# Attention and FFN block: the rotary projections in other slots, the row's normalisation in one place, its buffer shared

## The chip, the cores and the metric

The kernel runs on one core of a Trainium2 chip. Time is device microseconds (us) of the execution. The kernel before takes 1390.95 us, the median of three runs (1386.91 to 1391.23).

## The reference

The input `x` has 8 rows of 512 tokens and 256 channels. Each row is normalised, goes through attention and through a feed-forward part, and both results are added to `x`.

```python
xn = _layernorm(x)
x = x + attn(xn, Wq, Wk, Wv, Wo) + ffn(xn, ...)
# attn: 32 query heads, 8 key/value heads of 64, rotary embedding of q and k,
#   scores = q k^T / 8, allowed where j <= i and i - j < 128, softmax, times v, times Wo
# ffn: Walsh-Hadamard transform (sign, 256), x @ W_up.T and x @ W_gate.T (1024), silu(gate) * up,
#   Walsh-Hadamard transform (sign, 1024), x @ W_down.T
```

## The kernel before

The weights of the feed-forward part get their Hadamard transform once. Every large product is then made of three matmuls of a high and a low part (`three`, L898 to L900), so a 128x512 projection of 256 channels is a block of six matmuls on TensorE (PE), and a pass of two output tiles of `wo` is a block of twelve.

The loop runs over the 8 rows (b). Each row has two stages.

The FFN stage takes eight hidden tiles j (`gate` and `up` blocks, then `down(j - 2)`), in the four steps n of `HIDDEN_AFTER`. In steps 1 and 2 the two blocks of query projection `q1` and `q2` stand between `gate` and `up` (the `alternate` lines at L1077 to L1087). At the end come two value blocks (v0, v1).

The attention stage has 35 slots n (0 to 34). A unit n is one key/value head group g = n // 4 and one tile of 128 query tokens i = n % 4. What happens to unit n:

- PE: `scores(n)` in slot n (S, 16 small matmuls where i is 0, else 24).
- VectorE (DVE): `fold(n)`, a predicated copy (L822 or L827) and the maximum (L829).
- ScalarE (ACT): `exps(n)`, four exponentials with their sums (L596).
- DVE: `inverse_sum(n)`, the reciprocal of the sums (L834), in slot n + 1. If slot n + 1 is odd (`early`), it stands before `fold(n + 1)`, else behind it.
- GpSimd (POOL): `normalise(n)` (L488).
- PE: `transposes(n)` in slot n + 2 (TR), ACT: `t_copy(n)`, POOL: `mask(n)` (L496), and in an even slot n + 4 or n + 3 PE's two `values_mixed` (O), ACT's `o_copy` and DVE's `o_low`.

Between the transposes and the values of a slot, PE runs that slot's fillers: the remaining projections of queries and keys (`ROPE_SLOTS`, two blocks each, at the two slots given), the value blocks, the `wo` passes (slots 7, 11, 15, ... and 9, 13, 17, ...) and, in slot `X_SLOT` = 24, the eight transposes of the next row's normalised input (`x`). The projections of `k0` and `q0` in slots 26 to 32 are the next row's. After both blocks of a projection DVE has multiplied them with cosine and sine into `prod` (`products`, L712, two instructions of 1.2 us), and POOL makes `qy` or `ky` of it (`rotate`, L464 and L466), ahead of its `mask` in the loop step behind the second slot. From there SP's DMAs spread it into `q_stack` and `k_stack`.

All fillers and FFN blocks share the two banks of `PROJ` in turn, by the list `USES`: a block waits until the block two places earlier in that list has been read (`bank`, `has_read`). Each engine runs its own instructions in program order and waits at semaphores; nothing is reordered. SP's queue too is in order: weights of the ring (`load_wq`, `load_wo`), the stacks, the next row's input, the output.

In row 0 the weights `wq` and `wo` are split into high and low parts on the way: `wq_high` / `wo_high` on ACT behind `exps(n)`, and `wq_low` / `wo_low` on DVE in the same slot, at the slots of `WQ_SPLIT_SLOT` and `WO_SPLIT_SLOT`. From row 1 on they come ready from DRAM.

DVE's `row_normalised` (L695) writes the next row's `xn` in four pieces, one in each of slots 20 to 23.

## Time and profile before

| | |
|---|---|
| median of 3 runs | 1390.95 us (1386.91 to 1391.23) |
| the profiled execution | 1390.95 us, its span 1389.2 us |
| PE (matmul) | 1332.2 us busy, 96% |
| DVE | 900.5 us, 65% |
| ACT | 754.5 us, 54% |
| POOL | 682.5 us, 49% |

The span is the time from the first to the last instruction; 1.75 us of the execution lie around it. Matmuls overlap one another in the records, so the step from one block's start to the next one's start is what a block costs, and a stall shows as a longer step with the idle time in brackets.

### The profile page before, as it was taken

What the parts mean: (1) busy time and instruction counts of PE and PEld (TensorE: products, weight loads), DVE (VectorE), ACT (ScalarE), POOL (GpSimd) and SP (SyncE); (2) the same over time, 40 slices, a digit from 0 to 9 for tenths busy, and PEclk for the clock granted to TensorE, in tenths of its full rate; (3) what the DMA queues carried; (4) which work ended last, traced back from release to release, by engine and by line L of the source; (5) the groups of instructions that cost most, each with busy time, mean ns of one, the idle gap of its engine ahead of it and who ended that gap; (6) DMA issues with size and microseconds to landing.
All of it is one profiled execution on the core that took longest, in us unless ns stands there. A gap on an engine that the chain in (4) does not pass through costs nothing.

```text
span 1389.2 us, 34054 instructions
## 1 busy us (share of the span) xinstructions
PE 1332.2 (96%) x12776; PEld 1037.0 (75%) x12776; DVE 900.5 (65%) x1496; ACT 754.5 (54%) x2685; POOL 682.5 (49%) x719
## 2 busy tenths in 40 slices
PE   6798888999999999999999999999999999999998
PEld 3586666877778777777778777787777877777776
DVE  6657774477755777457764677547775577745775
ACT  2346664266733666256662666526663366624665
POOL 5226553266541766236652465426654176623664
PEclk9899999999999999999999999999999999999999
DMA  6214441424322342323414144142432234231332
GB/s 236 67 63 134 125 124 54 138 74 116 103 86 82 97 125 87 112 69 100 132 58 142 49 111 132 32 137 76 123 95 91 77 101 122 85 114 54 100 102 60
DMA packets 71554, 138.35 MB, mean 100 GB/s; under 512 B 15328, under 2 KB 29152, under 8 KB 71136
## 3 DMA queue, kind: packets, MB, share of 16 engines
q1 hardware_dynamic: 70400, 135.46, 33.7%
q8 instruction: 102, 1.67, 0.5%
q10 hardware_dynamic: 992, 0.73, 0.2%
q14 instruction: 60, 0.49, 0.1%
HBM read 73.21 MB, written 12.58 MB: 62 GB/s over the span
## 4 chain that ended last, share of the span: by engine, by line
PE 79%; DVE 7%; POOL 5%; ACT 5%; issue 3%; DMA 1%; SPq 0%; DVEq 0%; POOLq 0%
PE PROJ L898 14%; PE PROJ L899 13%; PE PROJ L900 13%; PE O L1072 13%; PE S L1042 11%; PE TR L1053 8%; ACT e_sb L596 2%; POOL e_sb L488 2%; PE S L898 2%; PE S L899 2%; PE S L900 2%; DVE S L822 1%; DVE negmax L829 1%; POOL p_cur L496 1%; PE S L982 1%
## 5 line engine op out<-in xcount | busy, mean ns | idle before, releaser
L596 ACT ACTIVATE e_sb<-S,negmax 128x128 f32<-128x128 f32 x1024 | 362.4, 369 | 127.4 <-DVE negmax L829 126.4
L488 POOL TENSOR_TENSOR e_sb<-e_sb,rinv 128x512 f32<-128x512 f32 x256 | 266.0, 1039 | 287.9 <-DVE rinv L834 262.6
L712 DVE TENSOR_TENSOR prod<-PROJ,rope_sb 128x1024 f32<-128x1024 f32 x160 | 195.5, 1222 | 86.4 <-PE PROJ L900 85.3
L1042 PEld LDWEIGHTS S<-k_stack,q_stack 64*64 64x64 f32 x5632 | 171.3, 133 | 72.0 <-issue 39.0
L822 DVE COPY_PREDICATED S<-diagonal_key,S 128x512 f32<-128x512 int8 x192 | 133.1, 693 | 124.4 <-PE S L1042 124.0
L1042 PE MATMUL S<-k_stack,q_stack 64*64 64x64 f32 (+2 forms) x5632 | 213.2, 275 | 0.0
L596 ACT ACTIVATION_READ_ACCUMULATOR e_sb<-S,negmax 128x1 f32 x1024 | 211.7, 207 | 0.0
L606 ACT ACTIVATE pt_sb<-TR 128x512 f32<-128x512 f32 x256 | 153.7, 600 | 91.1 <-PE TR L1053 87.9
L496 POOL TENSOR_SCALAR_AFFINE_SELECT p_cur<-pt_sb 128x512 f32<-128x512 f32 x256 | 163.2, 638 | 51.9 <-ACT pt_sb L606 46.6
L1053 PE MATMUL TR<-ident,e_sb 128*128 128x128 f32 x1024 | 167.6, 286 | 21.1 <-POOL e_sb L488 16.4
L829 DVE TENSOR_REDUCE negmax<-S 128x4 f32<-128x512 f32 x256 | 177.0, 691 | 8.8
L464 POOL TENSOR_TENSOR qy<-prod 128x512 f32<-128x512 f32 x64 | 82.2, 1284 | 199.8 <-DVE prod L712 199.7
L591 ACT ACTIVATE staging_rest<-PROJ 128x512 f32<-128x512 f32 x64 | 38.3, 598 | 236.0 <-PE PROJ L900 236.0
L898 PE MATMUL PROJ<-wo_ring,o_hi 128*128 128x256 f32 x512 | 152.9, 299 | 2.1 <-DVE xt_lo L668 2.1
L1053 PEld LDWEIGHTS TR<-ident,e_sb 128*128 128x128 f32 x1024 | 108.0, 141 | 48.8 <-POOL e_sb L488 26.9
L807 DVE TENSOR_TENSOR p_cur<-PROJ,staging_rest 128x512 f32<-128x512 f32 x64 | 44.3, 692 | 154.4 <-PE PROJ L900 153.8
L899 PE MATMUL PROJ<-wo_ring,o_hi 128*128 128x256 f32 x512 | 143.3, 280 | 0.0
L900 PE MATMUL PROJ<-wo_ring,o_lo 128*128 128x256 f32 x512 | 143.1, 280 | 0.0
L1072 PE MATMUL O<-pt_sb,v_sb 128*64 128x256 f32 x768 | 120.1, 391 | 9.0 <-POOL p_cur L496 7.3
L611 ACT ACTIVATE o_hi<-O 128x512 fp32r<-128x512 f32 x128 | 76.9, 600 | 84.5 <-PE O L1072 84.3
L1072 PE MATMUL O<-p_cur,v_step 128*64 128x256 f32 x768 | 116.0, 380 | 0.0
L898 PE MATMUL PROJ<-xt_hi,wq_ring 128*128 128x512 f32 x256 | 111.8, 437 | 2.9 <-DVE prod L712 1.9
(96 smaller groups left out, 2609.4 us busy)
## 6 DMA issues: line engine op xcount, KB each, us to landing
q_stack<-qy SPq DMA_DIRECT2D x512, 64.0 KB, 2.0
wq_ring<-wq_split_d SPq DMA_DIRECT2D x56, 512.0 KB, 3.5
wo_ring<-wo_split_d SPq DMA_DIRECT2D x56, 512.0 KB, 3.3
k_stack<-ky SPq DMA_DIRECT2D x256, 64.0 KB, 2.1
x_in<-x SPq DMA_DIRECT2D x8, 512.0 KB, 4.1
wq_split_d<-wq_ring SPq DMA_DIRECT2D x8, 512.0 KB, 3.7
wo_split_d<-wo_ring SPq DMA_DIRECT2D x8, 512.0 KB, 3.6
out<-acc SPq DMA_DIRECT2D x8, 512.0 KB, 4.9
```

The source lines that it names most:

```text
L488: nc.gpsimd.tensor_tensor(e, e, r, ALU.mult).then_inc(norm_done, 1)
L496: nc.gpsimd.affine_select(out=p_cur[:, n % 4, :, :], in_=pt_sb[:, n % 4, :, :], compare_op=ALU.is_ge, fill=0.0, base=0, pattern=[[0, REP], ...
L596: last = nc.scalar.activation(e_sb[:, n % 2, r, :], s_heads(n, 1)[:, r, :], ACT.Exp, bias=negmax[:, n % 2, r:r + 1], accum_out=rowsum[:, n ...
L606: nc.scalar.activation(pt_sb[:, n % 4, :, :], TR[:, :, :], ACT.Copy).then_inc(t_copied, 1)
L712: nc.vector.tensor_tensor(prod[:, 2 * part:2 * part + 2, :], both, rope_sb[:, :, :], ALU.mult).then_inc(prod_done, 1)
L829: nc.vector.tensor_reduce(negmax[:, n % 2, :], own, axis=AX.X, op=ALU.max, negate=True).then_inc(max_done, 1)
L898: nc.tensor.matmul(dst, lhs[0], rhs[0], start=first, stop=False)
L899: nc.tensor.matmul(dst, lhs[0], rhs[1], start=False, stop=False)
L900: return nc.tensor.matmul(dst, lhs[1], rhs[0], start=False, stop=last)
L1042: last = nc.tensor.matmul(dst[:, at:at + (blocks - 1) * step + 1:step, :], q_stack[rows, g % 2, slot, i * P + a * HP:i * P + (a + 1) * HP] ...
L1053: last = nc.tensor.transpose(TR[:, r, :], e_sb[:, n % 2, r, :], ident[:, :])
L1072: last = nc.tensor.matmul(O[odd * D:(odd + 1) * D, :].rearrange("p (m s q) -> p m s q", m=2, s=2)[:, :, n % 2, :], v[:, g * D:(g + 1) * D] ...
```

## The change

- `q2` leaves the FFN stage and is projected in slots 0 and 1. The two blocks of a projection stand in neighbouring slots, so that an odd slot can hold a projection block and a `wo` block (7, 11, 13, 17, 21, 27, 31), and some even slots hold no filler (12, 16, 20, 24, 26, 30, also 6). Value blocks 2 and 3 stand in slots 2 and 3.
- `early` is true where n % 4 is 2 or 3, no longer in the odd slots.
- `xn` is no buffer of its own: it lies on the first half of `prod`. The four pieces are written together in slot 24, behind a wait on `rotated` for the row's last projection, and the transposes `x` stand in slot 25, behind that slot's `wo` block.
- POOL copies `x_in` to `acc` before it rotates `q1`; `value_step` 2 and 3 stand in its steps 3 and 4.
- SP's order: `load_wq(b, 2)` ahead of `stack_k(0)`, the next row's input ahead of `stack_k(1)`, and in the loop over n the saves and loads of `wq` ahead of those of `wo`.
- In row 0 `wq` 4 is split in slot 5 (before 2) and `wq` 6 in slot 12 (before 13), where `wo` 2 is split too.

```diff
--- before.py
+++ after.py
@@ -69,12 +69,13 @@
 
     LAST_SLOT = STEPS + 2
 
-    ROPE_SLOTS = {("q", 3, 0): (0, 2), ("q", 4, 0): (4, 6), ("k", 1, 0): (8, 10), ("q", 5, 0): (12, 14),
-                  ("q", 6, 0): (16, 18), ("q", 7, 0): (20, 22), ("k", 0, NEXT): (26, 28), ("q", 0, NEXT): (30, 32)}
-    X_SLOT = 24
+    ROPE_SLOTS = {("q", 2, 0): (0, 1), ("q", 3, 0): (4, 5), ("q", 4, 0): (7, 8), ("k", 1, 0): (10, 11),
+                  ("q", 5, 0): (13, 14), ("q", 6, 0): (17, 18), ("q", 7, 0): (21, 22), ("k", 0, NEXT): (27, 28),
+                  ("q", 0, NEXT): (31, 32)}
+    NORM_SLOT = 24
 
     WQ_SPLIT_IN_FFN = {1: 2, 3: 3}
-    WQ_SPLIT_SLOT = {2: 4, 9: 5, 13: 6, 18: 7}
+    WQ_SPLIT_SLOT = {5: 4, 9: 5, 12: 6, 18: 7}
     WO_SPLIT_SLOT = {2: 0, 3: 1, **{4 * g + 4: g for g in range(2, NKV)}}
 
     def rope_jobs(b, n, stage):
@@ -85,15 +86,15 @@
     def fillers(b, n):
 
         found = []
-        if n in (1, 3):
-            found.append(("v", b, 0, 2 + n // 2))
+        if 2 <= n < TT:
+            found.append(("v", b, 0, n))
         for part in range(2):
             found += [(kind, row, m, part) for kind, m, row in rope_jobs(b, n, part)]
         if n >= TT + 3 and n % TT == 3:
             found.append(("wo", b, n // TT - 1, 0))
         if n >= 2 * TT + 1 and n % TT == 1:
             found.append(("wo", b, n // TT - 2, 1))
-        if n == X_SLOT and b + 1 < BATCH:
+        if n == NORM_SLOT + 1 and b + 1 < BATCH:
             found += [("x", b + 1, 0, c) for c in range(CT)]
         return found
 
@@ -103,7 +104,7 @@
     for b in range(BATCH):
         for n in range(4):
             for j in HIDDEN_AFTER[n]:
-                if n in (1, 2) and j == HIDDEN_AFTER[n][0]:
+                if n == 1 and j == HIDDEN_AFTER[n][0]:
                     USES += [("q", b, n, 0), ("gate", b, j, 0), ("q", b, n, 1), ("up", b, j, 0)]
                 else:
                     USES += [("gate", b, j, 0), ("up", b, j, 0)]
@@ -187,11 +188,11 @@
         e_sb = sb("e_sb", [P, 2, REP, P])
         pt_sb = sb("pt_sb", [P, 4, REP, P])
         p_cur = sb("p_cur", [P, 4, REP, P])
-        xn = sb("xn", [P, TT, C])
         scale_d_b = sb("scale_d_b", [P, C])
         had = sb("had", [P, 2, P])
         o_p = [sb(f"o_{s}", [P, REP // 2, T], f32r) for s in ("hi", "lo")]
 
+        xn = prod[:, 0:2, :].rearrange("p a (t c) -> p (a t) c", c=C)
         silu_sb = staging_rest[:, 0:T]
         h_sb = [p_cur[:, n, :, :].rearrange("p r q -> p (r q)") for n in range(2)]
         down_stage = pt_sb[:, :, :, :].rearrange("p a r q -> p (a r q)")
@@ -377,21 +378,20 @@
                                          qy[HALF * r:HALF * (r + 1), n % 2, part, :]
                                          ).then_inc(q_stacked[n % 2], 16)
 
+                load_wq(b, 2)
                 stack_k(0)
-                load_wq(b, 2)
                 stack_q(0)
                 load_wq(b, 3)
                 stack_q(1)
-                stack_k(1)
                 if b + 1 < BATCH:
                     wait_apart(sp, "sp", acc_init, b + 1)
                     sp.dma_start(x_in[:, :, :], x[b + 1, :, :].rearrange("(t p) c -> p t c", p=P)
                                  ).then_inc(x_loaded, 16)
-                for m in (4, 5):
-                    if not b:
-                        save_wq(m - 2)
-                    load_wq(b, m)
-
+
+                stack_k(1)
+                if not b:
+                    save_wq(2)
+                load_wq(b, 4)
                 for n in range(2, NKV):
 
                     order = (stack_q, stack_k) if n == KV_PER_TILE else (stack_k, stack_q)
@@ -400,19 +400,16 @@
                     if not b and n == 2:
                         save_wo(0)
                         save_wo(1)
-                        save_wq(4)
-                    if n == 2:
-                        load_wq(b, 6)
+                    if not b and 2 <= n <= 6:
+                        save_wq(n + 1)
+                    if 2 <= n <= 4:
+                        load_wq(b, n + 3)
+                    if 5 <= n <= 6 and b + 1 < BATCH:
+                        load_wq(b + 1, n - 5)
                     if n >= 3:
                         if not b and n >= 5:
                             save_wo(n - 3)
                         load_wo(b, n - 1)
-                    if not b and n >= 3 and n <= 5:
-                        save_wq(n + 2)
-                    if n == 4:
-                        load_wq(b, 7)
-                    if 5 <= n <= 6 and b + 1 < BATCH:
-                        load_wq(b + 1, n - 5)
 
                 if not b:
                     save_wo(5)
@@ -505,12 +502,11 @@
 
                 if not b:
                     rotate(b, "q", 0)
-                rotate(b, "q", 1)
                 pool.wait_ge(x_loaded, b * 16 + 16)
 
                 wait_apart(pool, "pool", out_stored, b * 16 + 16)
                 nc.gpsimd.tensor_copy(acc[:, :, :], x_in[:, :, :]).then_inc(acc_init, 1)
-                rotate(b, "q", 2)
+                rotate(b, "q", 1)
                 for n in range(STEPS + 2):
                     if 1 <= n <= STEPS:
                         normalise(n - 1)
@@ -518,8 +514,8 @@
                         rotate(row, kind, m)
                     if n >= 2:
                         mask(n - 2)
-                    if n in (0, 2, 4):
-                        value_step(1 + n // 2)
+                    if n in (0, 3, 4):
+                        value_step(max(n - 1, 1))
 
         @block.scalar
         def _(act):
@@ -690,10 +686,11 @@
                 dve.wait_ge(std_done, row + 1)
                 nc.vector.reciprocal(rstd[:, :], std[:, :]).then_inc(rstd_done, 1)
 
-            def row_normalised(row, t):
+            def row_normalised(row):
                 dve.wait_ge(rstd_done, row + 1)
-                nc.vector.tensor_scalar(xn[:, t, :], x_in[:, t, :], moments[:, t, 0:1], rstd[:, t:t + 1],
-                                        ALU.subtract, ALU.mult).then_inc(xn_done, 1)
+                for t in range(TT):
+                    nc.vector.tensor_scalar(xn[:, t, :], x_in[:, t, :], moments[:, t, 0:1], rstd[:, t:t + 1],
+                                            ALU.subtract, ALU.mult).then_inc(xn_done, 1)
 
             def x_low(row, c):
                 bank, _ = place("x", row, 0, c)
@@ -741,8 +738,7 @@
 
             row_stats(0)
             row_rstd(0)
-            for t in range(TT):
-                row_normalised(0, t)
+            row_normalised(0)
             dve.wait_ge(w_hi, 1)
             low(wk_p[1][:, :, :], kv_stage[:, 0, :, :], wk_p[0][:, :, :]).then_inc(w_lo, 1)
             for c in range(CT):
@@ -845,7 +841,7 @@
                     for n in range(FT // 2):
                         wd_low(n)
                 for n in range(1, 4):
-                    if n in (1, 2):
+                    if n == 1:
                         products(b, "q", n, 0)
                         products(b, "q", n, 1)
                     js = HIDDEN_AFTER[n]
@@ -863,7 +859,7 @@
                 dve.wait_ge(ffn_added, b + 1)
 
                 for n in range(LAST_SLOT + 1):
-                    early = n % 2
+                    early = n % 4 in (2, 3)
                     if 1 <= n <= STEPS and early:
                         inverse_sum(n - 1)
                     if n < STEPS:
@@ -878,8 +874,10 @@
                         wo_low(WO_SPLIT_SLOT[n])
                     if n == 1 and b + 1 < BATCH:
                         row_rstd(b + 1)
-                    if X_SLOT - TT <= n < X_SLOT and b + 1 < BATCH:
-                        row_normalised(b + 1, n - X_SLOT + TT)
+                    if n == NORM_SLOT and b + 1 < BATCH:
+
+                        dve.wait_ge(rotated, (b * JOBS + JOBS) * 2)
+                        row_normalised(b + 1)
                     for kind, row, m, part in fillers(b, n):
                         if kind == "wo":
                             wo_add(row, m, part)
@@ -1077,7 +1075,7 @@
                 for n in range(4):
                     for j in HIDDEN_AFTER[n]:
 
-                        alternate = n in (1, 2) and j == HIDDEN_AFTER[n][0]
+                        alternate = n == 1 and j == HIDDEN_AFTER[n][0]
                         for part, name in enumerate(("gate", "up")):
                             if alternate:
                                 project(b, "q", n, part)
```

Lines of the changed kernel have numbers of their own (its L818, L825, L830, L709 are L822, L829, L834, L712 of before). DVE in row 0, slots 28 and 29 and the start of 30. `S` and `negmax` rows are `fold`, `rinv` the reciprocal, `prod` the products, `o_lo` and `acc` the attention output's low part and the `wo` sum. Before:

```order
L827 COPY_PREDICATED S<-later_key,masked 128x4x128
L829 TENSOR_REDUCE negmax<-S 128x4
L834 RECIPROCAL rinv<-rowsum 128x4
L712 TENSOR_TENSOR prod<-PROJ,rope_sb 128x1024
L834 RECIPROCAL rinv<-rowsum 128x4
L822 COPY_PREDICATED S<-diagonal_key,S 128x4x128
L829 TENSOR_REDUCE negmax<-S 128x4
L668 TENSOR_TENSOR o_lo<-O,o_hi 128x2x256
L739 TENSOR_TENSOR acc<-PROJ,acc 128x512
L822 COPY_PREDICATED S<-diagonal_key,S 128x4x128
```

After:

```order
L823 COPY_PREDICATED S<-later_key,masked 128x4x128
L825 TENSOR_REDUCE negmax<-S 128x4
L830 RECIPROCAL rinv<-rowsum 128x4
L709 TENSOR_TENSOR prod<-PROJ,rope_sb 128x1024
L818 COPY_PREDICATED S<-diagonal_key,S 128x4x128
L825 TENSOR_REDUCE negmax<-S 128x4
L830 RECIPROCAL rinv<-rowsum 128x4
L664 TENSOR_TENSOR o_lo<-O,o_hi 128x2x256
L736 TENSOR_TENSOR acc<-PROJ,acc 128x512
L830 RECIPROCAL rinv<-rowsum 128x4
L818 COPY_PREDICATED S<-diagonal_key,S 128x4x128
```

The reciprocal of unit 28 stood ahead of `fold(29)`; now it stands behind it. The reciprocal of unit 29 now stands ahead of `fold(30)`.

POOL at the same place (units 28 and 29, the rotation of the next row's `k0`). `e_sb` rows are `normalise`, `ky` rows the rotation, `p_cur` rows `mask`. Before:

```order
L488 TENSOR_TENSOR e_sb<-e_sb,rinv 128x512
L464 TENSOR_TENSOR ky<-prod 128x512
L466 TENSOR_TENSOR ky<-prod 128x512
L496 AFFINE_SELECT p_cur<-pt_sb 128x512
L488 TENSOR_TENSOR e_sb<-e_sb,rinv 128x512
```

After:

```order
L485 TENSOR_TENSOR e_sb<-e_sb,rinv 128x512
L461 TENSOR_TENSOR ky<-prod 128x512
L463 TENSOR_TENSOR ky<-prod 128x512
L493 AFFINE_SELECT p_cur<-pt_sb 128x512
L485 TENSOR_TENSOR e_sb<-e_sb,rinv 128x512
```

The order is the same; what feeds its first row and what waits for its fourth (PE's values in slot 30, now without a filler ahead of them) is not.

PE at the `x` transposes, from the last two matmuls of the `wo` block before them (before: in slot 23, then slot 24) :

```order
L899 MATMUL PROJ<-wo_ring,o_hi 128x256
L900 MATMUL PROJ<-wo_ring,o_lo 128x256
L1042 MATMUL S<-k_stack,q_stack 64x64 x2
L1042 MATMUL S<-k_stack,q_stack 64x128 x2
L1042 MATMUL S<-k_stack,q_stack 64x64 x2
L1042 MATMUL S<-k_stack,q_stack 64x128 x2
L1053 MATMUL TR<-ident,e_sb 128x128 x4
L929 MATMUL PROJ<-ident,xn 128x128 x8
L1072 MATMUL O<-p_cur,v_sb 64x2x128 x2
```

After (slot 25, then the scores of slot 26):

```order
L896 MATMUL PROJ<-wo_ring,o_hi 128x256
L897 MATMUL PROJ<-wo_ring,o_hi 128x256
L898 MATMUL PROJ<-wo_ring,o_lo 128x256
L927 MATMUL PROJ<-ident,prod 128x128 x8
L1040 MATMUL S<-k_stack,q_stack 64x2x64 x2
L1040 MATMUL S<-k_stack,q_stack 64x192 x2
L1040 MATMUL S<-k_stack,q_stack 64x64 x2
L1040 MATMUL S<-k_stack,q_stack 64x2x64 x2
```

The eight transposes moved from behind a slot's own scores to directly behind a `wo` block, and the values of that slot no longer follow them.

## Rows read from the trace of the kernel before

**Rows 1.** The page: span and TensorE's busy time, share, instructions.

```profile
span 1389.2 us, 34054 instructions
PE 1332.2 (96%) x12776; PEld 1037.0 (75%) x12776; DVE 900.5 (65%) x1496; ACT 754.5 (54%) x2685; POOL 682.5 (49%) x719
```

**Rows 2.** Windows: us, busy time and instructions of each engine, clock, DMA.

```profile
564.30:610.30 46.00, 45.94 (x254) 38.76 (x252) 20.90 (x33) 13.11 (x22) 6.96 (x5) 1.00 0.37 109
610.30:635.20 24.90, 23.54 (x277) 17.23 (x276) 17.77 (x30) 16.54 (x69) 18.41 (x19) 1.00 0.27 78
635.20:729.00 93.80, 93.05 (x1065) 71.59 (x1064) 69.25 (x119) 62.55 (x243) 57.61 (x65) 1.00 0.35 96
95.00:232.40 137.40, 120.30 (x1341) 90.39 (x1340) 93.56 (x160) 84.37 (x322) 76.28 (x83) 0.98 0.36 108
```

**Rows 3.** Timeline, PE in slots 2 and 3 (row 3): start, us, what [idle].

```profile
614.92 0.89 PE L1042 MATMUL S<-k_stack,q_stack 64*64 64x128 f32 x24
...
615.74 0.66 PE L1053 MATMUL TR<-ident,e_sb 128*128 128x128 f32 x4
...
617.73 0.89 PE L1042 MATMUL S<-k_stack,q_stack 64*64 64x128 f32 x24
...
618.77 0.66 PE L1053 MATMUL TR<-ident,e_sb 128*128 128x128 f32 x4 [0.16 <-POOL e_sb L488]
```

**Rows 4.** Timeline, DVE, ACT and POOL in slots 0 to 3 of row 3.

```profile
613.93 0.21 ACT L596 ACTIVATION_READ_ACCUMULATOR e_sb<-S,negmax 128x1 f32 x1
...
615.03 0.60 ACT L583 ACTIVATE v_sb<-PROJ 128x512 f32<-128x512 f32 x1 [0.88 <-PE PROJ L900]
...
615.99 0.69 DVE L822 COPY_PREDICATED S<-diagonal_key,S 128x512 f32<-128x512 int8 x1 [0.19 <-PE S L1042]
...
617.33 0.17 DVE L834 RECIPROCAL rinv<-rowsum 128x4 f32<-128x4 f32 x1
...
617.67 1.04 POOL L488 TENSOR_TENSOR e_sb<-e_sb,rinv 128x512 f32<-128x512 f32 x1 [2.10 <-DVE rinv L834]
```

**Rows 5.** Timeline, PE in slots 24 and 25 of row 7.

```profile
1352.42 0.66 PE L1053 MATMUL TR<-ident,e_sb 128*128 128x128 f32 x4
...
1353.00 0.65 PE L1072 MATMUL O<-p_cur,v_sb 128*64 128x256 f32 x4
...
1354.45 0.89 PE L1042 MATMUL S<-k_stack,q_stack 64*64 64x128 f32 x24
...
1355.49 0.66 PE L1053 MATMUL TR<-ident,e_sb 128*128 128x128 f32 x4 [0.16 <-POOL e_sb L488]
```

**Rows 6.** Timeline, POOL and PE in slots 29 and 30 of row 3.

```profile
710.73 1.04 POOL L488 TENSOR_TENSOR e_sb<-e_sb,rinv 128x512 f32<-128x512 f32 x1
...
714.14 0.66 PE L1053 MATMUL TR<-ident,e_sb 128*128 128x128 f32 x4
...
714.21 0.63 POOL L496 TENSOR_SCALAR_AFFINE_SELECT p_cur<-pt_sb 128x512 f32<-128x512 f32 x1
...
716.14 0.65 PE L1072 MATMUL O<-pt_sb,v_sb 128*64 128x256 f32 x4
...
717.06 0.60 PE L1072 MATMUL O<-pt_sb,v_sb 128*64 128x256 f32 x4
```

**Rows 7.** Timeline, PE and its weight load in FFN step 1 of row 3.

```profile
572.85 0.40 PE L898 MATMUL PROJ<-xt_hi,wq_ring 128*128 128x512 f32 x1
...
574.26 0.39 PE L898 MATMUL PROJ<-xt_hi,wgu_hi 128*128 128x512 f32 x1
...
575.81 0.19 PEld L898 LDWEIGHTS PROJ<-xt_hi,wq_ring 128*128 128x128 f32 x1 [0.43 <-DVE prod L712]
```

**Rows 8.** Timeline, DVE adds a `wo` block, FFN step 0.

```profile
573.05 0.69 DVE L739 TENSOR_TENSOR acc<-PROJ,acc 128x512 f32<-128x512 f32 x1
```

**Rows 9.** Waits of the whole run: total us, times, longest.

```profile
PE PROJ L898 <- DVE wq_ring L671: 0.8, 1, 0.8
```

**Rows 10.** Source L695: min/median/max ns.

```profile
L695 DVE TENSOR_SCALAR xn<-x_in,moments,rstd x32: 382/404/432, 7.7 to 1187.3; 128x256 f32<-128x256 f32 x32
```


## The prediction

> **What bounds the kernel now.** I read the page first: TensorE (PE) is busy for 1332.2 of 1389.2 us [rows 1]. That does not say how much of it is waiting inside overlapping matmuls, so I read busy time by stage in the steady rows, and then the timeline from one PE block's start to the next. One steady row takes 164.7 us: 46.0 in the FFN stage, 24.9 in slots 0 to 7, 93.8 in slots 8 to 34 [rows 2]. In the FFN stage PE idles 0.06 us, in the last stretch 0.75 (93.80 less 93.05), and only in slots 0 to 7 it idles 1.36. So in rows 1 to 7 PE's own issue is the limit, nearly without a gap, and a reordering can win there at most about 2 us a row; it can lose as soon as some slot is too short for what must arrive in it. Row 0's attention (95.0 to 232.4) takes 137.4 us where later rows take 118.7: PE idles 17.1 us there, because the weights are split on the way. No matmul is added or removed by the change: q2's two blocks of 1.40 us leave the FFN stage and enter the slots.
>
> **The rule that sets everything.** Unit n's scores reach its transposes by fold, exponentials, reciprocal, normalise. If the reciprocal of unit n stands behind `fold(n + 1)`, then transposes n cannot start before: end of scores n + 1, 0.25 us to the fold's start, 1.34 until the reciprocal starts, 0.34 to normalise, 1.04 for it, 0.06 to PE. In slot 2 scores end at 615.74, the fold starts at 615.99, the reciprocal at 617.33, normalise at 617.67, the transposes at 618.77: 3.03 us [rows 3, 4]. PE has four transposes and a projection (615.74 to 617.73, 1.99) and the next scores (614.92 to 615.74, 0.82) to do in that time, 2.81, and waits 0.22. The last row of the input shows the same in a slot that has no filler [rows 5]: from the transposes (1352.42) to the next scores (1354.45) 2.03, the scores 0.82, so 2.85 of cover; the next transposes start at 1355.49, 0.22 after the scores' end. Before, late reciprocals stood in even slots, whose values (1.45 or 1.88 us) and filler gave over 3.4 us of cover nearly everywhere. After, they stand in slots 4, 5, 8, 9, 12, 13, ...: among them are slots with a `wo` block and no values (9, 29; a `wo` block is as long as a projection, cover 2.81) and slots with values and no filler (12, 16, 20, 24; cover 2.85). Slots 4, 8 and 28 have a filler and values, slots 13, 17, 21 two fillers and slot 25 one and the `x` transposes; they have at least 3.4 and cost nothing.
>
> **The sum for rows 1 to 6, each.**
> - FFN stage: one of two places where PE waits for the products of the first query block goes. 574.26 to 575.81 is 1.55 where the block before took 1.41 (from 572.85), and the profile names DVE's products for the gap [rows 7]; the block behind a wait starts 0.1 slower: -0.25.
> - Late reciprocals in slots 9, 12, 16, 20, 24, 29: six times 0.22, +1.3.
> - Slot 30. POOL rotates `k0` in three steps: normalise 28, rotation 2.5, mask 27 (710.73 to 711.77; then until 714.21; mask done 714.84) [rows 6]: 3.1 us from the end of normalise to the end of mask. Values 27 need that mask. Before, PE came to them at 717.06, 2.2 us after it was ready, since a query block stood ahead (transposes 28 at 714.14, values from 716.14). Now normalise 28 ends just ahead of PE's transposes 28 (late reciprocal of slot 29), and the way to values 27 is only 0.58 (1352.42 to 1353.00 [rows 5]) + 0.92 (716.14 to 717.06) = 1.5 us. The wait is 3.1 + 0.05 - 0.06 - 1.5 = 1.6; I take +1.5. The same happens in slot 10 (rotation of q4), where a key block covers most of it: 1.99 + 0.92 = 2.9 against 3.1, +0.15. At the rotations behind slots 14, 18 and 22 the reciprocal is early, normalise is 2.5 us sooner, and I price nothing.
> - The `x` transposes in slot 25. The second four use the bank of the `wo` block directly before, two places earlier in the list, so they wait until DVE has added it. That addition starts 0.2 after the block's end (PE went on at 572.85 [rows 7], DVE starts at 573.05) and takes 0.69 [rows 8]; the first four transposes cover some 0.4 (the 1.99 above less a projection behind a change of shape). So at least 0.2 + 0.69 + 0.05 - 0.4 = 0.5; DVE has its fold and `o_low` ahead, 0.1 more: +0.6. The four `xn` pieces, 0.40 us each [rows 10] and a little overlapped, are 1.3 us of DVE in slot 24 instead of one in each of four slots. They start 1.77 after scores 24 end, are done at 3.1, and fold 25 could start at 3.1: no cost. The wait on `rotated` is over by then: POOL ends the rotation of q7 some 7.1 us after scores 22, DVE arrives at 9.1.
> - Slots 0 to 7. Here I walked the chain by the durations of rows 3 and 4, with scores 0 at 0. The exponentials of unit 0 end at 3.83 (613.93 + 0.21), and the reciprocal followed at once. Now fold 1 goes first, on DVE from 3.5 (when the products of q2, 1.2 us, are out) to 4.9, then the reciprocal; normalise 0 ends at 6.24 and transposes 0 start at 6.30, not 5.44: 0.86 wait. ACT's copy of value block 2, now in slot 2, stands ahead of its copy of transposes 0 and waits for PE's block (as it did at 615.03 in slot 1 [rows 4]): that makes transposes 1 wait 0.4 and, by the same copy of block 3, transposes 2 wait 0.65; slot 5's late reciprocal adds 0.2. Sum 2.15 against 1.77 that stood there; slot 8 starts at 26.76, of which 1.40 is the added block, against 24.90 [rows 2]: +0.46.
>
> Together -0.25 + 1.3 + 1.65 + 0.6 + 0.46 = 3.8 a row, 22.6 for six. Row 7 has no next row: -0.25 + 0.46 + 0.15 + six late reciprocals (9, 12, 16, 20, 25, 29) = +1.7.
>
> **Row 0.** The FFN stage gains 1.1: the 0.25 and the wait of 0.8 for the split weights of q2 [rows 9], which are no longer asked for so early. In the slots, DVE waits at each split for ACT, which comes to it only behind its exponentials, and PE's 17.1 us of idle time [rows 2] lie there. I walked the chain in the same way, roughly. In slots 2 to 6 the q4 split has moved on and q2 gives slack: about -1.3. In slots 12 to 24 two splits share slot 12, and the slots without filler (16, 20) have the mask of rotated q5 and q6 late as well: about +1.4 net. Slots 24 to 31 have the `xn` pieces behind a split and slot 30's mask: about +3.3. With -1.1 that makes +2.3; I take +2. Its bounds: -17, if every wait of the stage went, and +9, if the waits grew by half.
>
> SP's order costs nothing that I can see. q2 is rotated later (some 10 us into the stage, before the end of the FFN stage), but its stack was held back until scores 3 anyway and is needed in slot 8, at 26.8. The `wo` loads now stand behind a wait for the products of q5, q6, q7 (slots 14, 18, 22) and are used in slots 19, 23, 27, two or more slots after they land. If that cover were gone, PE would wait for a load at a `wo` block.
>
> Sum: 1390.95 + 22.6 + 1.7 + 2 = 1417.3. The profiled execution took 1390.95 us, which is the median, so nothing is to be shifted. **Forecast 1417 us.**
>
> **A rule against it.** The `xn` pieces now run beside normalise 23. One takes 382 to 432 ns, over all 32, which POOL's work overlaps in part [rows 10]: 0.05 us between the shortest and the longest, so I price nothing. The Trainium skill (SBUF — State Buffer, "SBUF: two separate sides") has a rule that speaks against the change: a VectorE instruction in a two-port mode and a GpSimd instruction shut each other out for a whole instruction. The trace shows no such wait for these pieces; what it would cost here is rival 5.
>
> **Rivals.**
> 1. Only the reciprocals, the `x` wait and the front cost; slot 30's mask wait is hidden, because normalise 28 comes sooner than I think. For it: before, mask 27 was ready 2.2 us early. Against: 3.1 us of POOL do not fit into 1.53. It takes 1.5 off six rows, 9 us: 1408. Chance 0.20.
> 2. The new wait on `rotated` is late: POOL's rotation of q7 (2.5 us) ends after DVE arrives in slot 24, and fold 25 slips by up to 2.4. For it: DVE's `prod` may not be overwritten earlier. Against: 2 us of slack by my walk. 7 rows by 2.4: 1434. Chance 0.12.
> 3. The other side: faster. Odd and even slots become more equal (4.69 and 2.82 before; 4.22 and 2.64 or 3.29 after), and row 0's waits, which lie where a split meets a short slot, go: -17 at most. It wins if row 0 loses its waits and rows 1 to 7 cost under 2.4 each; at 1.1 each the time is 1391 - 17 + 8 = 1382. Against: splits now meet slots of 2.64, and nothing in the walk of the later rows halves. Chance 0.08.
> 4. The change only moves waits about: what slot 30 and the reciprocals cost, slots 0 to 7 and row 0 give back, within 4 us of 1391. Chance 0.05.
> 5. POOL's normalise 23 (1.04 us) and the `xn` pieces exclude one another: one of them is 1.0 late, seven times, +7: 1424. Against: rows 10. Chance 0.05.
>
> The forecast's own case gets 0.50, with 1409 to 1427 as its own range (a fifth of the terms of rows 1 to 7 either way, row 0 off by 5). The range that should hold the time 8 times in 10 is 1400 to 1435: it takes in rivals 1, 2 and 5. A change of under 0.3% (4 us) can't be told from none here. Slower by more: 0.87, same 0.05, faster 0.08.
>
> **What would show it.** In rows 1 to 6 of the profile after: PE waits of 1.5 us on `p_cur` in slot 30 (values), 0.2 on `e_sb` at transposes 8, 11, 15, 19, 23, 28, and 0.5 to 0.7 on `acc` inside the eight `x` transposes; a row near 168.5 us instead of 164.7. Wrong if slot 30 has no such wait, if DVE idles in slot 24 for POOL, or if row 0's attention is shorter than 137.4 + 2.8.

## The result, and the profile after

The changed kernel takes 1424.8 us (median of four, 1423.8 to 1425.8) against 1389.7 before (now four runs): a ratio of 1.0256 (95% interval 1.0243 to 1.0271), 35 us slower. The forecast was 1417, with 1400 to 1435 for the range and 0.87 for slower. The direction and the range held. 8 of the 35 us were not foreseen; by the sums below they are row 0's, since two misses inside the other rows nearly cancel. Executions of the kernel before fall into two groups, in the series beside e9 eight at 1386.3 to 1387.9 us (granted clock 0.994) and seven at 1390.3 to 1390.9 (0.990 or 0.991), so a difference of 3 us or less between two kernels is read from the lengths of their stages and not from the totals.

The page and the windows after, for the stretches of [rows 1, 2]: FFN stage of row 3, its slots 0 to 7, its slots 8 to 34, all slots of row 0.

```profile
span 1424.1 us, 34061 instructions
PE 1339.1 (94%) x12776; PEld 1043.0 (73%) x12776; DVE 904.1 (63%) x1496; ACT 752.2 (53%) x2685; POOL 677.3 (48%) x719
580.74:624.01 43.27, 42.86 (x243) 36.55 (x241) 18.54 (x31) 13.10 (x22) 3.99 (x3) 1.00 0.38 108
624.01:650.86 26.85, 24.79 (x284) 18.45 (x284) 18.85 (x31) 17.83 (x75) 19.51 (x20) 1.00 0.29 78
650.86:749.94 99.08, 95.46 (x1071) 73.03 (x1070) 71.42 (x119) 60.90 (x235) 58.83 (x65) 1.00 0.32 93
91.30:242.70 151.40, 130.41 (x1353) 97.45 (x1352) 97.16 (x162) 84.83 (x322) 79.13 (x85) 0.93 0.34 101
```

The same matmuls are issued (x12776), and PE's busy time hardly grew; what grew is the time between blocks. Row 3's FFN stage after, 43.3 us, is 0.3 longer than that of the rows beside it (42.9). In slots 8 to 34 PE idled 0.75 us before and idles 3.6 now (99.08 less 95.46). Row 0's slots went from 137.4 to 151.4, of which 2.8 is q2, and its granted clock from 0.98 to 0.93.

From the start of one PE block to that of another, in the two traces (us):

| stage | predicted | measured |
|---|---|---|
| FFN of row 0, beyond the 2.8 of q2 that left it | -1.1 | -0.95 |
| slots of row 0, beyond that 2.8 | +3.4 | +11.2 |
| rows 1 to 6, FFN stage to FFN stage | +22.6 | +22.9 |
| row 7 | +1.7 | +1.7 |
| sum | +26.6 | +34.9 |

Inside a steady row (+4.2, predicted +3.8) the waits stand where they were named. First slot 30, PE and POOL of row 3, to be held against [rows 6]: values 27 wait for the mask, the mask for the rotation.

```profile
733.06 1.04 POOL L485 TENSOR_TENSOR e_sb<-e_sb,rinv 128x512 f32<-128x512 f32 x1 [2.21 <-DVE rinv L830]
...
734.06 1.27 POOL L461 TENSOR_TENSOR ky<-prod 128x512 f32<-128x512 f32 x1
...
734.15 0.66 PE L1051 MATMUL TR<-ident,e_sb 128*128 128x128 f32 x4 [0.15 <-POOL e_sb L485]
...
735.28 1.26 POOL L463 TENSOR_TENSOR ky<-prod 128x512 f32<-128x512 f32 x1
...
736.50 0.63 POOL L493 TENSOR_SCALAR_AFFINE_SELECT p_cur<-pt_sb 128x512 f32<-128x512 f32 x1
...
737.19 0.65 PE L1070 MATMUL O<-pt_sb,v_sb 128*64 128x256 f32 x4 [1.37 <-POOL p_cur L493]
```

The reader is to see three POOL instructions back to back behind a normalise that waited for DVE's reciprocal, and transposes 28 with the 0.15 in brackets that a late reciprocal leaves (0.22 from block start to block start). Then slots 24 and 25 of the same row, where the x transposes stand:

```profile
713.12 2.41 DVE L692 TENSOR_SCALAR prod<-x_in,moments,rstd 128x256 f32<-128x256 f32 x4
...
713.39 1.04 POOL L485 TENSOR_TENSOR e_sb<-e_sb,rinv 128x512 f32<-128x512 f32 x1 [1.56 <-DVE rinv L830]
...
714.38 0.69 POOL L493 TENSOR_SCALAR_AFFINE_SELECT p_cur<-pt_sb 128x512 f32<-128x512 f32 x1
...
715.46 0.68 DVE L818 COPY_PREDICATED S<-diagonal_key,S 128x512 f32<-128x512 int8 x1
...
716.39 0.60 PE L927 MATMUL PROJ<-ident,prod 128*128 128x128 f32 x4
...
717.44 0.68 DVE L736 TENSOR_TENSOR acc<-PROJ,acc 128x512 f32<-128x512 f32 x1
```

Four pieces of 0.40 us took 2.41 us instead of 1.3; the fold behind them starts at 715.46, and the addition that frees the bank starts at 717.44, 1.05 after the `wo` block's end (716.39), where the prediction had 0.2. The x block lasts 2.37 us instead of 0.97: 1.40, where I had 0.6.

### The profile page after: what moved, and what is told of

Read it like the earlier page. It is cut to its first block and busy times, and to the rows that moved or that the text cites. A ratio compares the mean times of both kernels' runs of the same rounds, so it can differ in the third digit from the quotient of the medians.

```text
span 1424.1 us, 34061 instructions
## 1 busy us (share of the span) xinstructions
PE 1339.1 (94%) x12776; PEld 1043.0 (73%) x12776; DVE 904.1 (63%) x1496; ACT 752.2 (53%) x2685; POOL 677.3 (48%) x719
## 5 line engine op out<-in xcount | busy, mean ns | idle before, releaser
L709 DVE TENSOR_TENSOR prod<-PROJ,rope_sb 128x1024 f32<-128x1024 f32 x160 | 195.0, 1219 | 58.6 <-PE PROJ L898 49.7
L1040 PE MATMUL S<-k_stack,q_stack 64*64 64x128 f32 (+2 forms) x5632 | 214.7, 276 | 0.0
L818 DVE COPY_PREDICATED S<-diagonal_key,S 128x512 f32<-128x512 int8 x192 | 132.9, 692 | 116.1 <-PE S L1040 115.1
L825 DVE TENSOR_REDUCE negmax<-S 128x4 f32<-128x512 f32 x256 | 176.9, 691 | 8.8
L896 PE MATMUL PROJ<-wo_ring,o_hi 128*128 128x256 f32 x512 | 148.1, 289 | 0.0
L897 PE MATMUL PROJ<-wo_ring,o_hi 128*128 128x256 f32 x512 | 143.1, 280 | 0.0
L500 POOL TENSOR_TENSOR v_step<-v_sb 128x512 f32<-128x512 f32 x24 | 30.9, 1289 | 199.8 <-ACT v_sb L579 199.8
```

Source lines behind the costliest of these rows:

```text
L709: nc.vector.tensor_tensor(prod[:, 2 * part:2 * part + 2, :], both, rope_sb[:, :, :], ALU.mult).then_inc(prod_done, 1)
L825: nc.vector.tensor_reduce(negmax[:, n % 2, :], own, axis=AX.X, op=ALU.max, negate=True).then_inc(max_done, 1)
L896: nc.tensor.matmul(dst, lhs[0], rhs[0], start=first, stop=False)
L897: nc.tensor.matmul(dst, lhs[0], rhs[1], start=False, stop=False)
L1040: last = nc.tensor.matmul(dst[:, at:at + (blocks - 1) * step + 1:step, :], q_stack[rows, g % 2, slot, i * P + a * HP:i * P + (a + 1) * HP] ...
```

## The experiments

The slots column is the length of the slots' stage in a steady row and in row 0 (before 118.7 and 137.4; the change 125.9 and 151.4), in us, from each profile.

| run | edit | us | ratio to before, 95% | slots, steady / row 0 |
|---|---|---|---|---|
| e1 | change, old pattern | 1417.4 | 1.0202 [1.0181, 1.0222] | 124.6 / 151.1 |
| e2 | before, new pattern | 1424.4 | 1.0256 [1.0239, 1.0273] | 122.9 / 145.9 |
| e3 | change, x pieces spread | 1425.5 | 1.0256 [1.0235, 1.0276] | 126.2 / 148.9 |
| e4 | change, x pieces in slot 22 | 1422.6 | 1.0241 [1.0223, 1.0259] | 126.2 / 148.9 |
| e5 | change, wo loads first | 1422.0 | 1.0242 [1.0226, 1.0258] | 125.9 / 147.8 |
| e6 | change, split in slot 13 | 1425.6 | 1.0268 [1.0251, 1.0285] | 125.9 / 151.4 |
| e7 | before, q0 in 31 and 32 | 1385.4 | 0.9973 [0.9961, 0.9984] | 118.0 / 137.9 |
| e8 | e1, e3, e5, e6, x in slot 24 | 1400.3 | 1.0088 [1.0073, 1.0102] | 122.7 / 147.7 |
| e9 | change, slot 29 early | 1411.7 | 1.0168 [1.0146, 1.0190] | 124.1 / 146.9 |
| e10 | e4, x in slot 24 | 1418.5 | 1.0217 [1.0197, 1.0238] | 125.3 / 147.9 |
| e11 | e5, e9, e10 | 1403.5 | 1.0107 [1.0090, 1.0123] | 123.5 / 144.9 |
| e12 | e7, wo splits apart | 1385.6 | 0.9978 [0.9968, 0.9987] | 118.0 / 138.3 |

**The pattern and the slots (e1, e2).**

```
e1 (in the change):  -  early = n % 4 in (2, 3)      +  early = n % 2
e2 (in before):      -  early = n % 2                +  early = n % 4 in (2, 3)
```

> The changed kernel with one line put back: the reciprocal of the unit before stands ahead of the fold in odd slots, as it did, and not in slots 2 and 3 of each four. Theory (cover of a late reciprocal decides): late ones now stand in even slots, of which 6, 12, 16, 20, 26 and 30 have values and no filler, so six or seven waits of 0.22 us at the transposes stay, in other slots than now; what goes is the wait of 1.6 on mask 27 in slot 30, that of 0.2 in slot 10, and about 1 of the 2.1 in slots 0 to 7. That is 2.6 to 2.9 a row: about 1405 us (1402 to 1409), with a V block of slot 30 near 1.9 us and the x block unchanged at 2.4. Rival A (the pattern carries all of the loss): period back at 164.7, 1392. Rival B (the pattern is neutral, the slots carry the loss): 1424.

> The kernel before with the new pattern of reciprocals alone (ahead of the fold in slots 2 and 3 of each four), nothing else. Theory (cover): slot 5 has neither filler nor values, so transposes 4 wait 3.03 - 0.58 - 0.82 = 1.6 us; slots 9, 13, 17, 21, 25, 29 give 0.22 each (1.3, one or two of them more where no filler stands); slot 1 costs about 0.8; slot 30 costs nothing, because a query block stands ahead of its values. About 3.5 a row, 8 rows: 1418 us (1411 to 1424). Rival A (the pattern is neutral by itself): 1390. Rival B (the pattern alone explains the whole loss of the change, 35 us): 1425, but then with the waits of the changed kernel in slot 30 and at the x block.

The pattern alone, on the old slots, costs as much as the whole change, and putting it back takes 7 of the 35 us off. So the two halves don't add: 2.6% for the pattern and 2.0% for the slots, and 2.6% for both. On the new slots, too, the old pattern is the better of the two. In e2 the rule of the cover gave each wait: PE in slots 5 and 6 of row 3.

```profile
641.55 0.88 PE L1042 MATMUL S<-k_stack,q_stack 64*64 64x128 f32 x24
644.00 0.66 PE L1053 MATMUL TR<-ident,e_sb 128*128 128x128 f32 x4 [1.56 <-POOL e_sb L488]
```

From scores to transposes 2.45 instead of 0.82, a wait of 1.63 where 1.6 was expected, and 0.22 for each of the late reciprocals named but that of slot 25, where it was 1.1 (at transposes 24). My expectation of e2 was 6 us short: slot 25, and row 0, which I had priced like the others (its slots grew by 8.5). In e1 it was 12 us short: slots 0 to 7 wait 2.6 (1.06 and 1.49 at transposes 1 and 2) instead of 1.1, 0.54 came up behind the x block, and row 0 gave nothing back. The part that was tested for, slot 30's wait, did go.

**Slot 30's wait (e9).**

```
-  early = n % 4 in (2, 3)
+  early = n % 4 in (2, 3) or n == STEPS - 3
```

> The changed kernel with one reciprocal put early: in slot 29 that of unit 28 stands ahead of the fold, all else as changed. Theory (POOL's order normalise 28, rotation of k0, mask 27 starts 2 us too late because the reciprocal is late): the values in slot 30 lose their wait of 1.59 us and transposes 28 their 0.22; three early slots in a row (29, 30, 31) give back 0.2 to 0.4 at the fold. -1.5 in each of rows 0 to 6, nothing in row 7: -10, 1414. Rival (the rotation itself is what the mask waits for, however early it starts): the wait stays over 1 us, 1422 to 1425.

Steady rows lose exactly the two waits (125.9 to 124.1: 1.8), and row 0 loses 4.5, of which 2.0 lie in slots 12 to 24, ahead of the edit (see the clock, below). POOL's same three instructions, in slots 29 and 30 of row 3 of e9:

```profile
721.48 1.04 POOL L485 TENSOR_TENSOR e_sb<-e_sb,rinv 128x512 f32<-128x512 f32 x1
721.71 0.66 PE L1051 MATMUL TR<-ident,e_sb 128*128 128x128 f32 x4
...
722.47 1.30 POOL L461 TENSOR_TENSOR ky<-prod 128x512 f32<-128x512 f32 x1
...
723.73 1.28 POOL L463 TENSOR_TENSOR ky<-prod 128x512 f32<-128x512 f32 x1
...
724.96 0.63 POOL L493 TENSOR_SCALAR_AFFINE_SELECT p_cur<-pt_sb 128x512 f32<-128x512 f32 x1
...
725.11 0.65 PE L1070 MATMUL O<-pt_sb,v_sb 128*64 128x256 f32 x4
...
726.02 0.60 PE L1070 MATMUL O<-pt_sb,v_sb 128*64 128x256 f32 x4
```

They are as long as before, 1.04, 1.30, 1.28 and 0.63; only their start moved, and the values run through (the last row has no bracket). Rival 1 of the prediction, that this wait is hidden, is out. The 0.2 to 0.4 that I expected three early slots to give back did not come.

**The x pieces and POOL (e3, e4, e10).**

```
e3, e4:  -  xn = prod[:, 0:2, :]...        +  xn = sb("xn", [P, TT, C])
         -  if n == NORM_SLOT ...: dve.wait_ge(rotated, ...), row_normalised(b + 1)
e3:      +  if NORM_SLOT - TT <= n < NORM_SLOT ...: row_normalised(b + 1, [n - NORM_SLOT + TT])
e4:      +  if n == NORM_SLOT - 2 ...: row_normalised(b + 1)      (behind the slot's products)
e10:     e4, and   -  if n == NORM_SLOT + 1 ...     +  if n == NORM_SLOT ...      (x in fillers)
```

> The changed kernel with the normalised x in a buffer of its own and its four pieces one in each of slots 20 to 23, as before; the x transposes stay in slot 25 behind the wo block, and the wait on the rotation goes. Theory A (the pieces in slot 24 are held up by POOL's normalise and mask, fold 25 comes late and with it the addition that the x transposes wait for): the pieces last 0.38 to 0.43 us again, the x block goes from 2.37 to about 1.5 us (wait 0.5 to 0.6 instead of 1.4): -0.8 in each of seven rows, 1419. Theory B (the bank behind the wo block alone is the whole 1.4): x block unchanged, 1425.

> The changed kernel with the normalised x in a buffer of its own and its four pieces in a row in slot 22, behind the products of q7, where POOL's normalise (its reciprocal is early there) runs beside the fold and not beside the pieces. Theory A (POOL beside the pieces is what costs): four pieces in 1.3 to 1.6 us, the x block at about 1.5 us, 1419. Theory B (four pieces in a row are too much for one slot wherever they stand): a new wait of 0.5 us or more at the transposes or wo block of slot 23 in each row, and no gain: 1424 or more.

> The changed kernel with the normalised x in a buffer of its own, its four pieces in a row in slot 22, and the x transposes in slot 24, ahead of its values and with no wo block before them; the pattern stays. Theory (what the x block costs is its place behind the wo block and ahead of ACT's exponentials 25; the pieces' hold-ups by POOL are only how the wait shows): the 0.69 at the x block, the 0.45 at the key block of slot 28 and the 0.22 at transposes 23 go, the 0.73 of slot 22 stays: -1.3 a row in seven rows against the same kernel with x in slot 25 (1422.6): 1413. Rival (the wait moves on once more): within 2 us of 1422.6, with a new wait of 1 us or more in slots 24 to 26.

The pieces' row (min/median/max ns, all 32), in the change, in e3 and in e4:

```profile
L692 DVE TENSOR_SCALAR prod<-x_in,moments,rstd x32: 383/408/1157, 8.0 to 1221.9; 128x256 f32<-128x256 f32 x32
```

```profile
L692 DVE TENSOR_SCALAR xn<-x_in,moments,rstd x32: 382/680/1175, 7.8 to 1216.5; 128x256 f32<-128x256 f32 x32
```

```profile
L692 DVE TENSOR_SCALAR xn<-x_in,moments,rstd x32: 403/407/413, 7.9 to 1213.3; 128x256 f32<-128x256 f32 x32
```

One instruction on one shape takes 0.41 us where POOL is still (e4), and up to 1.18 where it isn't (e3; 1.16 in the change). One piece of the change began at 713.42, just behind the start of normalise 23 (713.39), and ended at 714.57, 0.15 after the end of it (714.42). The row of before [rows 10] could not show this. None of its pieces began more than 0.28 us ahead of the end of a POOL instruction, and those of 0.43 us did just that. In row 3 of before the rotation ended at 693.12 and the piece 0.15 later, at 693.27:

```profile
691.84 1.28 POOL L466 TENSOR_TENSOR qy<-prod 128x512 f32<-128x512 f32 x1
...
692.84 0.43 DVE L695 TENSOR_SCALAR xn<-x_in,moments,rstd 128x256 f32<-128x256 f32 x1
```

In e3, though spread as in the kernel before, they meet POOL at other moments than there, with a median of 0.68 against 0.40 [rows 10].

The mechanism is real, and without it ahead of the x block the time does not come back. In e3 the x block is down to 1.53 us (0.56 of waiting, the 0.6 of the prediction), and the steady row is 0.3 longer. A piece in slot 23 (0.67 us beside the rotation) makes fold 24 late, which is 0.77 at transposes 23 instead of 0.22; and the key block of slot 28 now waits 0.52:

```profile
715.91 0.66 PE L925 MATMUL PROJ<-ident,xn 128*128 128x128 f32 x4 [0.35 <-DVE acc L736]
```

```profile
725.59 0.51 PE L894 MATMUL PROJ<-xt_hi,wk_hi 128*128 128x512 f32 x1 [0.27 <-DVE prod L709]
```

In e4, where no piece is held up, the waits are 0.73 at the values of slot 24, 0.69 at the x block and 0.45 in slot 28. ACT has both x copies about its exponentials 25, and DVE has `x_low` ahead of fold 26. My reading is that as long as the x block follows the `wo` block, this chain loses the same time at one place or another; no run isolates it. e10 moves the block to slot 24, and only then the row gets shorter, by 0.9 against e4 (1.3 expected): those three waits go, and 0.97 comes up at transposes 24. Expectations of 1419 for e3 and e4 and 1413 for e10 were 6, 4 and 5 us too low, each time because a wait was counted as gone that was only passed on.

**Row 0 (e5, e6).**

```
e5:  save_wo / load_wo of each pass placed ahead of its save_wq / load_wq
e6:  -  WQ_SPLIT_SLOT = {5: 4, 9: 5, 12: 6, 18: 7}      +  {5: 4, 9: 5, 13: 6, 18: 7}
```

> The changed kernel with one thing moved in SP's list: within each pass the save and the load of wo stand ahead of the save and the load of wq, so that no wo load waits behind the products of q5, q6 or q7. Nothing changes for PE, DVE, ACT or POOL. Theory (in row 0 the raw wo comes late for its split): load of wo 4 issued near 168 us instead of 176.7, of wo 5 near 185 instead of 194; the waits of 4.7 us in slots 20 and 21 and some 4 of the 7 in slot 25 of row 0 go; its attention stage 151.4 becomes 143 to 146, rows 1 to 7 stay: 1417 to 1419 against 1424.8. Rival (the splits' places on ACT and DVE set row 0, the loads are not last): attention of row 0 within 1 us of 151.4, 1424.

> The changed kernel with the split of wq 6 in slot 13 instead of 12, where wo 2 is split too. Theory (two splits in one slot, and POOL's rotation of k1 and mask beside DVE's halves of them, 1.78 and 1.12 us instead of 0.69, make the 4.0 us of waits in slots 12 to 14 of row 0): those go down to 1 to 1.5, slots 12 to 15 of row 0 take some 16 instead of 18.6, row 0 gains 2.5, 1422. Rival (splits cost the same wherever they stand, since DVE and ACT have no free time in row 0): 1424.8, slots 12 to 15 down and slots 16 to 19 up by the same.

In e5 `wo` 4 is issued at 164.5 instead of 176.7, and the wait in slot 20 that I had put down to it is unchanged. PE in slot 20 of row 0, the change and e5:

```profile
173.40 0.65 PE L1070 MATMUL O<-p_cur,v_sb 128*64 128x256 f32 x4
175.66 1.12 PE L1070 MATMUL O<-pt_sb,v_sb 128*64 128x256 f32 x4 [1.61 <-POOL p_cur L493]
```

```profile
172.38 0.65 PE L1070 MATMUL O<-p_cur,v_sb 128*64 128x256 f32 x4
174.63 1.12 PE L1070 MATMUL O<-pt_sb,v_sb 128*64 128x256 f32 x4 [1.60 <-POOL p_cur L493]
```

The bracket names the releaser: mask 17, which stands behind the rotation of q6 on POOL. So the load is not what ends this wait. e5 still gains 3.6 us in row 0, where 5 to 8 were expected: 1.2 in slots 24 to 27, and 2.3 from slot 28 on, where a stretch of half clock is missing (below). In the total its gain is small against the spread: 1.0242 [1.0226, 1.0258] beside the change's 1.0256 [1.0243, 1.0271]. e6 gains nothing: slots 12 to 15 go from 18.6 to 19.9, slots 16 to 23 from 35.3 to 34.2, slots 24 to 27 from 20.5 to 22.5 and the tail from 31.1 to 28.8. My reading of the double split in slot 12 fell. What sets row 0's waits is therefore open, but for the mask in slot 20.

What the profiles show besides is TensorE's clock. The windows in row 0's slots and just behind them in which the granted clock is 0.50, of the change and of before:

```profile
147.61:151.03 3.42, 3.26 (x10) 2.58 (x10) 2.56 (x5) 1.73 (x8) 2.32 (x4) 0.50 0.25 101
174.92:181.75 6.83, 6.09 (x41) 4.44 (x42) 1.98 (x5) 3.33 (x11) 2.28 (x4) 0.50 0.47 143
202.23:205.64 3.41, 3.41 (x34) 2.62 (x35) 2.00 (x5) 0.70 (x3) 1.35 (x2) 0.50 0.55 193
222.71:229.53 6.82, 5.77 (x44) 3.65 (x39) 2.02 (x5) 2.63 (x11) 4.36 (x5) 0.50 0.31 112
```

```profile
195.92:199.34 3.42, 3.42 (x35) 3.07 (x34) 2.75 (x6) 1.50 (x8) 1.36 (x2) 0.50 0.35 132
230.06:236.88 6.82, 6.33 (x18) 4.25 (x19) 0.00 (x0) 1.19 (x2) 0.44 (x1) 0.50 0.44 142
```

In these windows PE was busy at half clock (1.2 GHz instead of 2.4) for 18.5 us after and 9.8 before. If all of that work took twice as long and none of it was hidden, 9.3 and 4.9 us were lost, 4.4 more in the change. That is an estimate from above. Ahead of row 0's slots it is the other way round, 6.2 us after and 11.1 before, so that the whole run has 24.8 against 20.8. In row 0's slots alone it is 18.5 against 5.3, at most 6.6 of their +11.2.

Two pairs of runs show what one such stretch costs. Up to slot 28 the change and e9 are the same program. Behind the same wait ahead of transposes 12, in slot 14 of row 0, the change is at half clock and e9 is not:

```profile
147.77 1.12 PE L1051 MATMUL TR<-ident,e_sb 128*128 128x128 f32 x4 [2.44 <-POOL e_sb L485]
```

```profile
146.44 0.66 PE L1051 MATMUL TR<-ident,e_sb 128*128 128x128 f32 x4 [2.43 <-POOL e_sb L485]
```

The slot takes 8.7 us in the change and 7.3 in e9: 1.4 us. Before and e7 are the same program up to slot 29. Ahead of transposes 2, in slot 4 of row 0, both wait 2.79; before stays at full clock, and e7 does not (the last line is e7's window):

```profile
108.96 0.66 PE L1053 MATMUL TR<-ident,e_sb 128*128 128x128 f32 x4 [2.79 <-POOL e_sb L488]
```

```profile
108.45 0.66 PE L1053 MATMUL TR<-ident,e_sb 128*128 128x128 f32 x4 [2.79 <-POOL e_sb L488]
```

```profile
109.19:112.60 3.41, 3.41 (x12) 2.02 (x12) 1.98 (x3) 1.85 (x8) 2.73 (x3) 0.50 0.50 121
```

Slots 4 to 7 of row 0 take 18.7 us in both: there PE would have waited anyway, and the stretch cost nothing. So what a stretch of half clock costs depends on whether PE has a wait behind it that takes it up.

In or just behind a PE wait stands each fall of the change in these slots: 2.4 us at transposes 12 (slot 14), 1.6 in slot 20, 3.4 at the x block, 2.1 at transposes 28 (slot 30). A long wait does not always bring a fall: it did not in slot 4 of before, nor behind the 1.56 in rows 1 to 7 of e2. Of before's second stretch 4.4 us lie in the FFN stage of row 1 (48.45 us there, 46.0 in most rows); after, none do, which is why rows 1 to 6 measured +22.9 and not 6 x 4.2 = 25. e6 has only 8.6 us at half clock and is no faster: there waits took the place. How row 0's loss divides between waits and clock is therefore open, with 0 to 6.6 us for the clock.

**A gain that I had not seen (e7, e12).** In the change the values of slot 34 wait 0.34 instead of 0.97.

```
e7:   -  ("q", 0, NEXT): (30, 32)        +  ("q", 0, NEXT): (31, 32)
e12:  e7, and   -  WO_SPLIT_SLOT = {2: 0, 3: 1, ...}     +  {5: 0, 7: 1, ...}
```

> The kernel before with the next row's q0 blocks in slots 31 and 32 instead of 30 and 32, nothing else. Theory (my reading of the only gain of the changed kernel that I had not foreseen: ACT's copy of transposes 31 is held up by the table load, and the query block in slot 31 hides 0.63 of the 0.97 that the values of slot 34 wait): slot 34's wait 0.97 to 0.34, slot 30 loses its cover and gets 0.22 at transposes 28: -0.4 in seven rows, 1386.5 against 1389.7, ratio 0.998. Rival A (values 27 wait in slot 30 as in the changed kernel, 1.6): +0.8 a row, 1395. Rival B (nothing moves): 1389.7.

> The kernel before with q0 in slots 31 and 32, and the splits of wo 0 and wo 1 in slots 5 and 7 instead of 2 and 3, where wo 0 shares slot 2 with wq 4. Row 0 alone is touched. Theory (two splits in one slot hold up the fold behind them): row 0's waits of 2.85, 1.0, 0.55 and 1.35 us in slots 2 to 6 shrink by 2 to 3 us in sum, 1383 against 1385.4. Rival (as with the split moved to slot 13: the waits only move to slots 5 to 9): 1385.4 within 1.

The values' second half in slot 34 of row 3, before and in e7:

```profile
728.00 0.65 PE L1072 MATMUL O<-pt_sb,v_sb 128*64 128x256 f32 x4 [0.75 <-POOL p_cur L496]
```

```profile
723.50 0.65 PE L1072 MATMUL O<-pt_sb,v_sb 128*64 128x256 f32 x4
```

The bracket is gone, slot 34 waits 0.34 as in the change, the steady row is 0.7 shorter, and slot 30 gained no wait: the reciprocal of unit 28 is early there (slot 29 is odd), so my 0.22 was out of place. e7, at 1385.4 us, is faster than both kernels, 0.27% or some 4 us below before (interval 0.16 to 0.39%). e12 adds nothing: slots 4 to 7 of row 0 from 18.7 to 17.8, slots 8 to 11 from 14.6 to 16.8.

**Putting the terms together (e8, e11).**

> The changed kernel with the old pattern of reciprocals, x normalised into its own buffer in slots 20 to 23 and transposed in slot 24, the wo loads ahead of the wq loads in each pass, and wq 6 split in slot 13: what is left of the change is q2 in the slots and the new places of the blocks. Against the kernel with the pattern alone put back (1417.4): the x wait of 1.4 and the 0.5 behind it go, and 0.2 in slot 24, in seven rows: -15; row 0 by the wo loads and the split -6 to -10. So 1393 to 1396. Rival (the waits move on, as those of the two x variants did: each had a smaller x wait and a new one of the same size beside it): 1405 or more, with new waits at the transposes.

> Three edits to the changed kernel together: slot 29's reciprocal early, x in its own buffer made in slot 22 and transposed in slot 24, and the wo loads ahead of the wq loads. If the waits are separate, the gains add: 1424.8 - 10 - 12 - 3 = 1400 (1397 to 1404), and what is left over the kernel before is the front (0.5), five late reciprocals (1.1) and the rest of row 0. Rival (they share one chain and don't add): 1408 or more.

e11 is at 1403.5. Its three parts, each measured alone, gave 13.1 (e9), 6.2 (e10) and 2.8 (e5) against 1424.8: 22.1, so 1402.7. By the ratios, each against before on its own chip, it is 1.0256 less 0.0088, 0.0039 and 0.0014, 1.0115 against 1.0107. By the medians the terms add within a microsecond. In the steady row they do too: 1.8 (e9) and 0.7 (e10) off 125.9 make 123.4, and e11 has 123.5. In row 0 they do not: alone they take 4.5, 3.5 and 3.6 us off its slots, together 6.6. Of e9's 4.5, the 2.0 ahead of its edit are the clock's and are not there in e11, so that the agreement of the totals is in part luck. e8 came out 5 us above what I expected; its row is 1.9 shorter than that of e1 (2.1 expected), but row 0 gained 3.4 instead of 6 to 10. In it PE still waits 2.55 a row in slots 0 to 7 at transposes 1 and 2, where all waits of these slots before came to 1.8.

## Why the prediction held, and where not

- **The cover rule held.** Six late reciprocals at 0.22, at transposes 8, 11, 15, 19, 23 and 28, as named. e2 shows the same rule in a slot with no cover at all, 1.63.
- **Slot 30: 1.59, said 1.5; slot 10: 0.21, said 0.15; FFN stage: -0.25, as said; slots 0 to 7: 26.85 less 24.90 less 1.40 = 0.55, said 0.46.**
- **The x block was mis-sized: 1.40 instead of 0.6.** The step that failed is "The four `xn` pieces [...] no cost": priced by rows in which no piece began well inside a POOL instruction, so that their short range (382 to 432 ns) was no evidence against rival 5. They lasted 2.41 us. The Trainium skill (SBUF — State Buffer, "SBUF: two separate sides") says that a VectorE instruction in a two-port mode and one of GpSimd exclude each other; the trace agrees for these pieces (up to 1157 ns for one in the change, 403 to 413 in e4). So rival 5 was right on the mechanism, and the 0.8 above my 0.6 are its doing (0.56 of wait in e3, where the pieces do not stand ahead of that addition). That its 1424 is also the measured time is luck, as the excess of the total lies in row 0; and with the pieces moved away (e3, e4) the steady row is not shorter.
- **Slot 34 was missed: -0.63.** I had listed the moved q0 blocks as a loss of cover in slot 30 only, and not asked which later wait they cover. The two misses in the steady row, +0.8 and -0.63, cancel nearly; part of the agreement in rows 1 to 6 is luck, and so is the clock's 2.2 in the FFN stage of row 1.
- **Row 0 was mis-sized: +11.2 in its slots instead of +3.4**; with the FFN stage's -0.95 that is +10.3, outside the bound of +9 that I had set. The step that failed is the rough walk of the slots. With q2's 2.8 counted out (half in slots 0 to 7, half in 8 to 11, where q4's second block now stands), slots 0 to 7 changed by -1.7 (said -1.3), slots 8 to 11 by +1.2 (no term), slots 12 to 24 by +4.0 (said +1.4) and slots 25 to 34 by +7.7 (said +3.3); 1.0 of the last is the x block, which moved there from slot 24. The walk had named the late masks in slots 20 and 30 and gave them too little, and it had no term for the granted clock. "SP's order costs nothing" failed by some 1.2 us of waits (e5, slots 24 to 27).
- Rival 2, the wait on `rotated`, never showed: in slot 24 DVE's pieces start 0.1 after its reciprocal. Rivals 3 and 4 needed row 0 to give something back, and it lost 11.2.

## What to carry to other kernels

Price a reordering by cover: the chain that must arrive against the work that stands in between, slot by slot, and look also for waits that a moved block now covers. Price an order rule (which of two instructions goes first in which slot) and a table of slots together: here the rule alone cost 2.6%, the slots alone 2.0% and both 2.6%. A wait taken away at its place is a gain only if the chain behind it gets shorter; the next wait on the same chain tells, in the trace of that experiment.

## What the runs showed of the hardware

The same VectorE instruction on fp32 tiles of 128x256 in SBUF took 0.38 to 0.43 us or up to 1.18 us, depending on what GpSimd did at that moment; each piece that began inside a POOL instruction of the change ended 0.15 us after that instruction. Both engines' rows must be read by time and not by mean. The splits of `wq` 6 and `wo` 2 in row 0 show it as well, 1.78 and 1.12 us instead of 0.69 with POOL's rotation and mask beside them (POOL's mask itself took 1.10 instead of 0.63):

```profile
142.25 1.78 DVE L667 SCALAR_TENSOR_TENSOR wq_ring<-wq_stage,wq_ring 128x512 fp32r<-128x512 f32 x1 [2.49 <-ACT wq_ring L545]
143.96 1.12 DVE L664 TENSOR_TENSOR wo_ring<-wo_stage,wo_ring 128x512 fp32r<-128x512 f32 x1
```

In row 0 of the change the granted clock fell to half in or behind PE waits of 1.6 to 3.4 us. The same wait of 2.79 us was followed by a fall in e7 and by none in before. What a fall cost depended on what came next: 1.4 us in slot 14 of the change, nothing in slot 4 of e7.
